# Second and third attention: softmax denominators by way of DRAM instead of transposes

## The edit

It acts where `lanes` is 1. SyncE stores the denominators' rows of `osb` (one or two transfers for a tile) to DRAM, loads them as 128 partitions of 16 numbers, stores VectorE's reciprocals of these, and spreads each row of reciprocals over its head's partitions of `rx` (four or eight transfers). The reciprocals come a slot later than before and earlier in VectorE's order of the slot; the product reads `rx` from SBUF instead of a PSUM bank, and the product and the projection come a slot later too. `osb` has four buffers instead of two, and the new tiles two. The swaps of the second attention's rotation join the slots of SyncE's order. The transposes, the repeats on GpSimd and the scores' waits for reciprocals and products are gone in these two stages; the stage has one slot more at its end. In the first attention (`lanes` 2) the scores' waits stand ahead of the content products of the bank they protect, and VectorE takes the product ahead of the reciprocals.

```diff
-    LG, LD, LRT, LY = LV, LV, LV + 1, LV + 2
+    by_dma = steps.lanes == 1
+    LG = LV
+    LD, LRT, LY = (LV + 1, LV + 2, LV + 3) if by_dma else (LV, LV + 1, LV + 2)
+    OSB = 4 if by_dma else 2
+    STORES, SPREADS = per, 4 * per
...
+            def store_dens(i, e):
+                sp.wait_ge(S["gathered"], total(i, 4, e + 1) + CREDIT)
+                carry_waits(core, sp)
+                for k in range(per):
+                    whole = osb[e % 4][:, :]
+                    rows, width = whole.ap[0][0], [list(d) for d in whole.ap[1:]]
+                    src = bass.AP(whole.tensor, whole.offset + (16 + k) * rows, [[32 * rows, 4], *width])
+                    sp.dma_start(den_rows[e % 4][4 * k:4 * k + 4, :], src).then_inc(S["dens_stored"], 16)
+
+            def load_dens(i, e):
+                sp.wait_ge(S["dens_stored"], total(i, 64 * STORES, 16 * STORES * (e + 1)) + CREDIT)
...
+                sp.dma_start(dq[e % 2][:, :], den_rows[e % 4].rearrange("r (p c) -> (r p) c", c=16)).then_inc(S["dens_loaded"], 16)
+
+            def store_recips(i, e):
+                sp.wait_ge(S["recip"], total(i, 4, e + 1) + CREDIT)
...
+                sp.dma_start(recip_rows[e % 4].rearrange("r (p c) -> (r p) c", c=16), rq[e % 2][:, :]).then_inc(S["recips_stored"], 16)
+
+            def spread_recips(i, e):
+                sp.wait_ge(S["recips_stored"], total(i, 64, 16 * (e + 1)) + CREDIT)
...
+                for k in range(per):
+                    for g in range(4):
+                        r0 = 32 * g + hd.dv * k
+                        sp.dma_start(rxs[e % 2][r0:r0 + hd.dv, :], recip_rows[e % 4][4 * k + g:4 * k + g + 1, :].to_broadcast([hd.dv, cols])
+                                     ).then_inc(S["spread"], 16)
+
+            def slot(i, s):
+                for e in ending(i, s, LG):
+                    store_dens(i, e)
+                for e in ending(i, s, LD):
+                    store_recips(i, e)
+                for e in ending(i, s, LG):
+                    load_dens(i, e)
+                for e in ending(i, s, LD):
+                    spread_recips(i, e)
+                if in_loop(i):
+                    steps.swaps(sp, B, S, s % NQ, 2 * i + s // NQ + 1)
...
-                pe.wait_ge(S["recip"], total(i, 4, begun(s, LD)) + CREDIT)
-                pe.wait_ge(S["normed"], total(i, 4, begun(s, LRT)) + CREDIT)
+                if lanes == 1:
+                    pe.wait_ge(S["residual"], total(i, 4, begun(s, LY)) + CREDIT)
+                else:
+                    pe.wait_ge(S["recip"], total(i, 4, begun(s, LD)) + CREDIT)
                 if steps.content:
-                    for j in range(4):
+                    for j in (1, 2, 0, 3):
+                        if j == 2:
+                            pe.wait_ge(S["normed"], total(i, 4, begun(s, LRT)) + CREDIT)
...
-                for e in ending(i, s, LD):
-                    denominators(i, s, e)
+                if not by_dma:
+                    for e in ending(i, s, LD):
+                        denominators(i, s, e)
...
             def recip(i, e):
+                if by_dma:
+                    dve.wait_ge(S["dens_loaded"], total(i, 64, 16 * (e + 1)) + CREDIT)
+                    dve.wait_ge(S["recips_stored"], total(i, 64, 16 * (e - 1)) + CREDIT)
+                    carry_waits(core, dve)
+                    dve.reciprocal(rq[e % 2][:, :], dq[e % 2][:, :]).then_inc(S["recip"], 1)
+                    return
...
             def norm(i, e):
+                if by_dma:
+                    dve.wait_ge(S["spread"], total(i, 64 * SPREADS, 16 * SPREADS * (e + 1)) + CREDIT)
+                    dve.wait_ge(S["projected"], 4 * i + e + CREDIT)
+                    dve.tensor_tensor(on[:, :], osb[e % 4][:, :], rxs[e % 2][:, :], ALU.mult).then_inc(S["normed"], 1)
+                    return
...
                     steps_in(i, s, 0)
+                if by_dma:
+                    for e in ending(i, s, LD):
+                        recip(i, e)
                 copies(i, s, (0, 1))
```

More of the change, by code:

```diff
@@ L650, in narrow_stage @@
         top = sb("top", [P, 2, H])
-        osb = [sb(f"osb{i}", [P, cols]) for i in range(2)]
+        osb = [sb(f"osb{i}", [P, cols]) for i in range(OSB)]
         rden = sb("rden", [P, H])
         rx = sb("rx", [P, cols])
+        if by_dma:
+            rxs = [rx, sb("rx1", [P, cols])]
+            dq, rq = [[sb(f"{s}{i}", [P, 16]) for i in range(2)] for s in ("dq", "rq")]
+            den_rows, recip_rows = [[nc.dram_tensor(f"a{n}_{s}{i}", (4 * per, cols), F32, kind="Internal").ap()
+                                     for i in range(4)] for s in ("den_rows", "recip_rows")]
         on = sb("on", [P, cols])
@@ L657, in narrow_stage @@
                   "turned_out0", "turned_out1", "turned_out2", "turned_out3", "values", "gathered", "dens", "recip", "repeated", "rep_turned",
-                  "normed", "projected", "residual", "stats", "aggregated", "v_set", "moments_kept"):
+                  "normed", "projected", "residual", "stats", "aggregated", "v_set", "rx_set", "moments_kept"):
             S[s] = sem(s)
+        if by_dma:
+            for s in ("dens_stored", "dens_loaded", "recips_stored", "spread"):
+                S[s] = sem(s)
         if head_bias:
@@ L744, in _ @@
                 load_weights(core, sp, k)
-            steps.sync(sp, core, B, S)
+            if not by_dma:
+                steps.sync(sp, core, B, S)
+                return
[7 more added lines that the diff above has]
+                    sp.dma_start(den_rows[e % 4][4 * k:4 * k + 4, :], src).then_inc(S["dens_stored"], 16)
@@ new lines, in load_dens @@
+            def load_dens(i, e):
+                sp.wait_ge(S["dens_stored"], total(i, 64 * STORES, 16 * STORES * (e + 1)) + CREDIT)
+                carry_waits(core, sp)
+                sp.wait_ge(S["recip"], total(i, 4, e - 1) + CREDIT)
+                carry_waits(core, sp)
+                sp.dma_start(dq[e % 2][:, :], den_rows[e % 4].rearrange("r (p c) -> (r p) c", c=16)).then_inc(S["dens_loaded"], 16)
+            def store_recips(i, e):
+                sp.wait_ge(S["recip"], total(i, 4, e + 1) + CREDIT)
+                carry_waits(core, sp)
+                sp.wait_ge(S["spread"], total(i, 64 * SPREADS, 16 * SPREADS * e) + CREDIT)
+                carry_waits(core, sp)
+                sp.dma_start(recip_rows[e % 4].rearrange("r (p c) -> (r p) c", c=16), rq[e % 2][:, :]).then_inc(S["recips_stored"], 16)
@@ new lines, in spread_recips @@
+            def spread_recips(i, e):
+                sp.wait_ge(S["recips_stored"], total(i, 64, 16 * (e + 1)) + CREDIT)
+                carry_waits(core, sp)
+                sp.wait_ge(S["normed"], total(i, 4, e - 1) + CREDIT)
+                carry_waits(core, sp)
+                for k in range(per):
[3 more added lines that the diff above has]
+                                     ).then_inc(S["spread"], 16)
@@ new lines, in slot @@
+            def slot(i, s):
[9 more added lines that the diff above has]
+                    steps.swaps(sp, B, S, s % NQ, 2 * i + s // NQ + 1)
+            sp.wait_ge(S["rx_set"], 2 + CREDIT)
@@ L747, in _ @@
+            steps.swaps(sp, B, S, 0, 0)
+            steps.swaps(sp, B, S, 1, 0)
+            all_quads(sp, slot)
         @block.tensor
@@ L757, in scores @@
                 pe.wait_ge(S["masked"], total(i, 2 * U, 4 * s) + CREDIT)
-                if lanes == 2:
-                    pe.wait_ge(S["step_out1"], total(i, NS, b * NS // 2 + NS // 2 + q * NS // NQ // 2) + CREDIT)
-                pe.wait_ge(S["residual"], total(i, 4, begun(s, LY)) + CREDIT)
-                pe.wait_ge(S["recip"], total(i, 4, begun(s, LD)) + CREDIT)
-                pe.wait_ge(S["normed"], total(i, 4, begun(s, LRT)) + CREDIT)
-                if steps.content:
-                    for j in range(4):
+                if lanes == 1:
+                    pe.wait_ge(S["residual"], total(i, 4, begun(s, LY)) + CREDIT)
+                else:
+                    pe.wait_ge(S["recip"], total(i, 4, begun(s, LD)) + CREDIT)
+                if steps.content:
+                    for j in (1, 2, 0, 3):
+                        if j == 2:
+                            pe.wait_ge(S["normed"], total(i, 4, begun(s, LRT)) + CREDIT)
+                        if j == 0:
+                            pe.wait_ge(S["step_out1"], total(i, NS, b * NS // 2 + NS // 2 + q * NS // NQ // 2) + CREDIT)
+                        if j == 3:
+                            pe.wait_ge(S["residual"], total(i, 4, begun(s, LY)) + CREDIT)
                         qt, heads, kw = units[4 * q + j]
@@ L879, in slot @@
                     steps_in(i, s, 2)
-                for e in ending(i, s, LD):
-                    denominators(i, s, e)
+                if not by_dma:
+                    for e in ending(i, s, LD):
+                        denominators(i, s, e)
                 if in_loop(i) and lanes == 2:
                     steps_in(i, s, 3)
```

(35 more changed lines are left out.)

## The computation

```python
def _L1_attn_ref(x, Wq, Wk, Wv, Wo, rel_emb):        # HD = 8
    q, k, v = heads_split(x @ Wq), heads_split(x @ Wk), heads_split(x @ Wv)
    q = q * cos + _rotate_half(q) * sin
    k = k * cos + _rotate_half(k) * sin
    scores = jnp.einsum('bhqd,bhkd->bhqk', q, k) / sqrt(HD) + bias
    scores = jnp.where(causal, scores, jnp.float32(-1000000000.0))
    attn = jax.nn.softmax(scores, axis=-1)
    ctx = jnp.einsum('bhqk,bhkd->bhqd', attn, v)
    return ctx.transpose(0, 2, 1, 3).reshape(b, s, d) @ Wo
```

## The kernel as it stood

| | |
|---|---|
| median of 3 runs | 2552.83 us (2552.71 to 2553.91) |
| profiled execution, its own time | 2551.04 us |
| its span | 2549.3 us |
| TensorE matmul busy | 2228.6 us, 87% |
| VectorE busy | 1804.3 us, 71% |
| ScalarE busy | 1450.0 us, 57% |
| GpSimd busy | 1342.7 us, 53% |
| DMA over the span | 80.02 MB, mean 31 GB/s |

### Profiler output for the unedited kernel

One profiled execution on the slowest core, in us unless ns is written; L12 is line 12 of the kernel. 1 busy time (PEld: TensorE's weight loads), 2 busy tenths in 40 slices (PEclk: granted clock), 3 DMA queues, 4 the chain that ended last, 5 costly groups with the idle time before them and its releaser, 6 DMA issues. The chain is left out here.

```text
span 2549.3 us, 71969 instructions
## 1 busy us (share of the span) xinstructions
PE 2228.6 (87%) x21029; PEld 1739.4 (68%) x21029; DVE 1804.3 (71%) x8012; ACT 1450.0 (57%) x3429; POOL 1342.7 (53%) x1522
## 2 busy tenths in 40 slices
PE   6999998797999808799998899779979999999986
PEld 4677776455677607677776677657867888888755
DVE  3788787566899725577887699855647777777746
ACT  2555454224788705477775466546647666677614
POOL 3888886003777543388785556523324555555401
PEclk8999999898999958899999999989989999999978
DMA  3111111532000116500001000000010000000001
GB/s 107 50 51 48 48 50 38 121 66 82 18 16 16 65 34 178 149 2 0 0 0 43 2 2 0 0 1 2 0 25 2 2 0 0 0 0 0 0 1 34
DMA packets 73305, 80.02 MB, mean 31 GB/s; under 512 B 12476, under 2 KB 58810, under 8 KB 72829
## 3 DMA queue, kind: packets, MB, share of 16 engines
q1 hardware_dynamic: 70844, 73.40, 9.9%
q0 software_dynamic: 2304, 4.79, 0.5%
HBM read 48.81 MB, written 9.76 MB: 23 GB/s over the span
## 5 line engine op out<-in xcount | busy, mean ns | idle before, releaser
L1125 POOL TENSOR_TENSOR a_sm<-a_sm,a_top 128x512 f32<-128x512 f32 x512 | 520.5, 1040 | 158.5 <-DVE a_top L915 158.5
L915 DVE CUSTOM_DVE_ANT_0 a_sm<-bank,cst 128x128 f32<-128x128 f32 (+1 forms) x1024 | 297.8, 353 | 101.6 <-PE bank L774 83.7
L1042 ACT ACTIVATE a_pr<-a_sm 128x512 f32<-128x512 f32 x512 | 314.2, 630 | 70.1 <-POOL a_sm L1125 44.6
L1052 ACT ACTIVATE a_pt<-bank 128x512 f32<-128x512 f32 x432 | 240.9, 592 | 129.4 <-PE bank L788 127.4
L788 PE MATMUL bank<-cst,a_pr 128*128 128x128 f32 x2304 | 307.1, 276 | 0.3 <-ACT a_pt L1052 0.2
L3019 POOL TENSOR_TENSOR a_pr<-a_sm,a_rden 128x512 f32<-128x512 f32 x192 | 196.4, 1044 | 196.8 <-DVE a_rden L2804 194.3
L788 PEld LDWEIGHTS bank<-cst,a_pr 128*128 128x128 f32 x2304 | 257.6, 142 | 29.8 <-issue 14.4
L808 PEld LDWEIGHTS bank<-a_pt,a_v 128*32 128x32 f32 x4608 | 117.6, 109 | 91.9 <-issue 81.3
L2778 DVE CUSTOM_DVE_ANT_0 a_sm<-bank,cst 128x256 f32<-128x256 f32 (+1 forms) x512 | 149.8, 353 | 28.6 <-PE bank L2657 25.6
L808 PE MATMUL bank<-a_pt,a_v 128*32 128x128 f32 x4608 | 155.7, 275 | 11.3 <-issue 5.5
L915 DVE CUSTOM_DVE_ANT_0 a_sm<-bank,bias 128x256 f32<-128x256 f32 (+1 forms) x512 | 146.1, 353 | 24.3 <-PE bank L774 22.7
(11 more groups left out here) (477 smaller groups left out, 5651.0 us busy)
## 6 DMA issues: line engine op xcount, KB each, us to landing
a_tr<-a_tt SPq DMA_DIRECT2D x340, 64.0 KB, 1.9
f_w<-in_l_w SPq DMA_DIRECT2D x40, 256.0 KB, 3.3
f_spread<-gate_rows SPq DMA_DIRECT2D x16, 512.0 KB, 8.2
W<-in_l_w SPq DMA_DIRECT2D x2, 2048.0 KB, 9.8
x_sorted<-in_l_blank SPq DMA_DIRECT2D x4, 660.0 KB
f_xin<-x_sorted SPq DMA_DIRECT2D x10, 264.0 KB, 4.1
a_rms<-rms_rows SPq DMA_DIRECT2D x17, 128.0 KB, 2.9
X<-in_x SPq DMA_DIRECT2D x4, 512.0 KB, 6.9
```

Source lines behind the costliest of these rows:

```text
L915: ins = dve.tensor_tensor_reduce(sm[j][:, m * kw:(m + 1) * kw], sbank[j][:, m * kw:(m + 1) * kw], mk, 1.0, 3.0e38, ALU.add, ALU.min, top[: ...
L1042: act.activation(pr[j][:, :], sm[j][:, :], ACT.Exp, scale=-1.0).then_inc(S["probs"], 1)
L1052: act.activation(pt[j][:, :], tbank[j % 2][:, :], ACT.Copy).then_inc(S[f"turned_out{j}"], 1)
L1125: pool.tensor_tensor(whole, whole, top[:, qt, a:a + m].unsqueeze(2).to_broadcast([P, m, kw]), ALU.subtract).then_inc(S["shifted"], 1)
```

## A guess before measuring

TensorE was taken to pace the steady part of both stages, with up to 63.7 us leaving it. Gains of 11 + 26 + 4 less 14 for the ends make 27 us: from 2,553 to 2,526 us, range 2,500 to 2,553.

## Measured

The edit cost 1.3% of the run time.

The changed kernel takes 2585.25 us (2582.55 to 2588.69), against 2552.77 us of the kernel before measured beside it: 1.0133 times as long (95% interval 1.0121 to 1.0145), 32.5 us slower. The prediction was 2,526 us, in a range from 2,500 to 2,553.

What follows compares the result with a forecast made beforehand.

Steps and rivals of the forecast that it cites:

- The chain of four transfers hides in the steady part: Both stages: four serial transfers per tile, about 8.6 us, hide in one to two slots of 5 to 6 us per half.
- The second attention gives back 11 us, up to VectorE's limit: Second attention: VectorE keeps its work, going from 93% to 98% busy, so a stage of some 235 us gives back about 11.
- The third gives back 26 us of 38.8: Third attention: 38.8 us of transposes leave TensorE; two thirds, 26 us, come back, with VectorE and GpSimd about 90% busy.
- The first attention gives 4 us by finer waits: First attention: only finer waits ahead of its scores, allowed 4 us of gain.
- The ends cost 7 us twice: End of second and third attention: the last tile's transfers don't hide, about 7 us each, 14 in all.
- The way to end slower: SyncE's single order makes each loading 1 us late, stopping masks and TensorE 64 us: 2,590 us; slower by over 0.2%, 0.13.

## Looking back

### Why the kernel became slower, and where the prediction failed

**The main cause.** In the second attention SyncE became an engine that sets the pace. Its issues take time of their own: 2.65 us for the eight transfers that spread a tile's reciprocals, 1.1 us for the two stores of its denominators, 1.16 us for each pair of swaps of the rotation, 11.2 us in each sequence of 16.9, and some 3.4 us more of waits in between, nearly all for landings, all in one order. In one steady sequence a gathered tile's store came 1.3 us late, behind swaps that had stood behind spreads. So VectorE stood idle ahead of the reciprocals (13.8 us in 220) and the swaps came late (GpSimd waited 16.8 us for one of the two pairs). Masks and residuals slipped, and TensorE's share in a steady stretch of 50 us fell from 97% to 86%. The stage went from 276.1 to 308.6 us, the 32.5 us of the whole loss. With half of the spreads left out it took 280.7 us, 27.9 us less, and the kernel 2559.3 us. With SyncE then held by empty instructions for 1.4 us per tile it went back to 298.3 us, and with all spreads issued but half of them one column wide it took 304.2 us. So 17.6 to 23.5 of those 27.9 us are SyncE's time of issuing, and 4 to 10 go with the transfers themselves. Between two profiles a stretch that no edit touched can differ by some 4 us, so these bounds are rough.

- **The chain of four transfers hides in the steady part: the step that failed.** The prediction added landing times, 8.6 us, and set them against slots of 5 to 6 us. The landing times were, if anything, too long (1.4 to 1.8 us measured for the load, the store of the reciprocals and the spreads of the third attention). What it put at nothing is the time of the engine that issues: SyncE has 12 transfers per tile and four more for the swaps of each sequence, 11.2 us of issuing in 16.9, one behind the other. With that, the chain of one tile took 9.9 us from the first store's issue (763.64) to the end of the last spread's (773.51), before that spread landed.
- **The second attention gives back 11 us, up to VectorE's limit.** Its six steady steps of four tiles took 12.8 us more. Even with half of the spreads left out they took 186.9 us against 189.9 before, 3.0 us less. The limit was there, VectorE being busy for 96% of these 186.9 us; but the prediction let VectorE keep its work, and it had got more: the product alone took 17.1 us of them instead of 9.3.
- **The third gives back 26 us of 38.8.** The six steady steps gave 7.9 us. The sum was mis-sized first: in the timeline of before, a group of four transposes moves TensorE on by 0.46 and 0.44 us where the group's busy time shows 0.63 and 0.60, since the ends of matmuls overlap with what follows. Two groups for 32 tiles are 28.8 us, not 38.8.

Start, us, line and operation of TensorE in the third attention of before:

```profile
1262.28 0.63 PE L830 MATMUL bank<-cst,a_osb 128*128 128x128 f32 x4
1262.74 0.60 PE L838 MATMUL bank<-cst,a_rx 128*128 128x128 f32 x4
1263.18 1.04 PE L788 MATMUL bank<-cst,a_pr 128*128 128x128 f32 x8
```

  Then another chain took over in that stage: ScalarE's copy of k, GpSimd's two spreads of it (2.04 us) and its shifts, an exponential, and a copy that the values wait for. With one of the two k spreads left out, the six steps fell from 214.7 to 207.2 us.
- **The first attention gives 4 us by finer waits.** The second attention began at 602.81 us instead of 602.63: nothing.
- **The ends cost 7 us twice.** They cost 6.6 and 2.0 us; but the beginnings, up to the first four finished tiles, took 13.0 and 5.3 us longer as well, which the sum didn't have. With half of the spreads left out the second attention's beginning took 7.7 of its 13.0 us less; what lengthens the third's stays open. The third attention's steady gain went there: -7.9 + 5.3 + 2.0 = -0.6.
- **The way to end slower.** It was named, SyncE's single order and reciprocals that wait 1 us per loading, with 2,590 us; it came at 2,585 with a chance of 0.13. Its mechanism is half of it: when the load was made to find its data ready, 11.5 us came back, and the late swaps took over the waiting. That its number came so close is luck: it set 64 us of waiting over both stages against a gain of 27, where VectorE waited 21.0 us for the loads, 18.1 of them in the second attention, and the gain didn't come.

A second effect was seen and costs little as long as SyncE paces the second attention. The product of a tile's outputs with the reciprocals now reads both inputs from SBUF and takes 1.40 us beside GpSimd's shifts, 0.69 without; the shifts lose time too. The Trainium skill says so in "SBUF — State Buffer", section "Who interferes with whom": a VectorE instruction with two SBUF inputs contends with a GpSimd instruction that reads SBUF, and the trace agrees (0.42 alone and 0.84 beside it, for the 256 columns of the second attention). But with half of the product left out the kernel took 2580.36 us, 4.9 us less, which is not clear of the noise, and the steady steps of neither stage moved.

### What to carry to other kernels

Cost a transfer twice: from issue to landing for whoever waits, and as time of the engine that issues it; add the second up over a period as for any other engine, together with the waits that stand in the same order. Work taken off the pacing engine is worth what the next chain leaves of it, so follow the chain through the engines that come next (in the third attention GpSimd was busy for 181.5 us of the 222.6 of the six steps before) ahead of counting on more, and take pitch from start to start rather than busy time. The Trainium skill ("DMA: Bandwidth & Descriptors", section "Rules for kernel authors") says that issuing from several engines saves nothing but issuing time; here that is the time that was short, but no run issued these transfers from another engine.

### What the runs showed of the hardware

Issuing time isn't one figure per transfer: SyncE needed 0.30 us for a spread of 8 partitions of 1 KB, 0.60 us for one of 32, 0.41 us for one of 16 partitions of 2 KB, and 0.56 us for one of 128. With the rows of four of the eight spreads cut from 1 KB to 4 bytes, SyncE needed as long (2.64 us for eight). So four larger transfers in place of eight gave SyncE nothing back; one in place of four took less of it, 0.56 us instead of 1.7 for a tile, but that was in the third attention, whose six steady steps took 215.5 us with it and 214.7 without.
